# Two-layer graph network with experts: a landing signal for each result half, and zero rows held for the last step's sums

## The diff under test

Each half of the result buffer gets a semaphore of its own in each layer, which its indirect DMA raises at landing and which starts at 16 by a small transfer at the start. VectorE copies the row numbers into a holding tile, and waits for a half's last landing before it rewrites that half's row numbers and rows; GpSimd no longer waits. In the second layer, and after the last expert of the first, VectorE waits for both halves at the end of an expert. The signal that lets GpSimd write the zero rows (`ends`) is given after the last step's sums are loaded, no longer before that step. In the second layer's last step the last block's sum comes after the mixer's second product and norm, no longer between its two products. Between the layers the messages of a step are stored ahead of its node rows, and the node rows of the last two steps go in one store after all messages.

```diff
--- before.py
+++ after.py
@@ -60,7 +60,7 @@
 
 MID = {"rows": ((0, LO),), "heads": ((0, HI),), "norm": ((1, LO),), "hidden": ((1, HI),),
        "aggs": ((2, ALL),), "elu": ((3, LO),), "ranks": ((3, HI),)}
-LAST = {"heads": ((0, ALL),), "norm": ((1, ALL),), "hidden": ((2, ALL),)}
+LAST = {"heads": ((0, ALL),), "norm": ((1, ALL),), "sums": ((2, ALL),)}
 NQ, NL = NS + 1, 3
 ds = bass.ds
 
@@ -114,6 +114,7 @@
         agg_rows1 = nc.dram_tensor("agg_rows1", (N, D + 1), F32).ap()
         rows_x = nc.dram_tensor("rows_x", (N, D), F32).ap()
         sorted_in = nc.dram_tensor("sorted_in", (E0 * CAP, D + 1), F32).ap()
+        marks = nc.dram_tensor("marks", (4, D), F32).ap()
         expert_rows = nc.dram_tensor("expert_rows", (N, D), F32).ap()
         tile_min = nc.dram_tensor("tile_min", (TR, TC), F32).ap()
         tile_max = nc.dram_tensor("tile_max", (TR, TC), F32).ap()
@@ -158,7 +159,7 @@
         pos_cur = sb("pos_cur", [B, 2, G], I32)
         p_tab = sb("p_tab", [B, NB])
         p_cur = sb("p_cur", [B, G])
-        ids_next = sb("ids_next", [B, 2])
+        ids_next, ids_held = sb("ids_next", [B, 2]), sb("ids_held", [B, 2])
         ids_cur = sb("ids_cur", [B, 2], I32)
         cnt = sb("cnt", [B, E0])
         count = sb("count", [B, E0])
@@ -288,7 +289,7 @@
         k4_full, k4_used = sem("key4_full"), sem("keys_used")
         aggt_free, aggs_ready, aggs_in = sem("agg_rows_stored"), sem("step_aggs_stored"), sem("step_aggs_loaded")
         w_full, w_free = pair("expert_w_full"), pair("expert_w_free")
-        y_stored = pair("results_landed")
+        y_landed = [pair(f"results{layer}_landed") for layer in range(2)]
         unit_in = h_act + h_dve
         unit_done = h_free + ht_full
         xa_in, xa_used = sem("x_rows_loaded"), sem("x_rows_used")
@@ -300,8 +301,7 @@
         pos_full, scattered = sem("positions_made"), sem("rows_scattered")
         routes_full, tails_known, tails_stored, sorted_done = (
             sem(n) for n in ("routes_made", "tails_known", "tails_stored", "results_stored"))
-        xin_full, xin_free, yout_free = (
-            sem(n) for n in ("sorted_rows_loaded", "sorted_rows_used", "results_out"))
+        xin_full, xin_free = sem("sorted_rows_loaded"), sem("sorted_rows_used")
         yout_full, ids_full, ids_free = pair("results_full"), sem("next_ids_full"), sem("next_ids_free")
         fout_full, fout_free = sem("f_out_full"), sem("f_out_stored")
         nodes_full, nodes_stored, head_stored = sem("nodes1_full"), sem("nodes1_stored"), sem("nodes1_head_stored")
@@ -348,7 +348,7 @@
         def _(sp):
             for s in (rowa_free, rowx_free, aggt_free, q_free):
                 sp.sem_inc(s, 16)
-            for s in (xin_free, yout_free, ids_free):
+            for s in (xin_free, ids_free):
                 sp.sem_inc(s, 1)
 
             def sorted_rows(layer):
@@ -443,11 +443,12 @@
             for s in range(NS):
                 sp.dma_start(y_big[:, G * s:G * s + G, :], rows(expert_rows, s)).then_inc(step_got[s], 16)
             for s in range(NS):
-                sp.wait_ge(nodes_full, s + 1)
-                sp.dma_start(rows(rows_b[:, 0:D], s), h_big[:, G * s:G * s + G, :]).then_inc(
-                    head_stored if s < 3 else nodes_stored, 16)
                 sp.wait_ge(msg_full, s + 1)
                 sp.dma_start(rows(feat1, s), msg[s % 2]).then_inc(msg_stored[s % 2], 16)
+                if s < 3:
+                    sp.dma_start(rows(rows_b[:, 0:D], s), h_big[:, G * s:G * s + G, :]).then_inc(head_stored, 16)
+            sp.dma_start(rows_b[3 * G * B:, 0:D].rearrange("(i p) d -> p i d", p=B), h_big[:, 3 * G:, :]).then_inc(
+                nodes_stored, 16)
             sp.dma_start(by_part(rows_b[:, D:2 * D]), n_big).then_inc(nodes_stored, 16)
 
             sp.dma_start(wn[:, :, :], wview(a["L1_gnn_weight"])).then_inc(l_c, 16)
@@ -512,6 +513,10 @@
             pool.sem_inc(const_full, 1)
 
             pool.dma_start(sorted_in[0:1, :], pad_rows[0:1, :]).then_inc(scattered, 16)
+            for layer in range(2):
+                for i in range(2):
+                    k = 2 * layer + i
+                    pool.dma_start(marks[k:k + 1, :], pad_rows[0:1, 0:D]).then_inc(y_landed[layer][i], 16)
             take(pool, scratch_free)
             pool.iota(t_iot, [[1, NT]], base=0, channel_multiplier=0,
                       allow_small_or_imprecise_dtypes=True).then_inc(tile_iota, 1)
@@ -565,19 +570,16 @@
             def results_out(layer, e):
 
                 trips = pool.value_load(pair_tab[0:1, e:e + 1], min_val=1, max_val=MAXP)
-                first = pool.value_load(before_tab[0:1, e:e + 1], min_val=e, max_val=2 * N // PT + e)
-                with pool.Fori(0, trips) as t:
+                with pool.Fori(0, trips):
                     for i in range(2):
                         take(pool, yout_full[i])
                         rows_of = bass.IndirectOffsetOnAxis(ap=ids_cur[:, i:i + 1], axis=0)
                         if layer == 0:
                             pool.indirect_dma_start(expert_rows, rows_of, y_out[:, i, :], None, bounds_check=N - 1,
-                                                    oob_is_err=False).then_inc(y_stored[layer], 16)
+                                                    oob_is_err=False).then_inc(y_landed[0][i], 16)
                         else:
                             pool.indirect_dma_start(out, rows_of, y_out[:, i, :], None, bounds_check=N - 1,
-                                                    oob_is_err=False, compute_op=ALU.add).then_inc(y_stored[layer], 16)
-                    pool.wait_ge(y_stored[layer], pool.snap((first + t + 1) * 32))
-                    pool.sem_inc(yout_free, 1)
+                                                    oob_is_err=False, compute_op=ALU.add).then_inc(y_landed[1][i], 16)
 
             def expert_results(layer):
 
@@ -960,6 +962,7 @@
                     for j in range(JF):
                         last = mm(ps_y[i % 2][0:B, 0:D], ht[:, j, B * i:B * i + B], w2m[:, j, :], j == 0, j == JF - 1)
                     last.then_inc(y_dve[i % 2], 1)
+                beside("sums", b, plan)
 
             def graph(b, plan):
 
@@ -1161,8 +1164,12 @@
                 copy_turned(2)
                 units(0, JF, lambda j: b1_col[:, j:j + 1], ACT.Relu)
                 beside("hidden", b, plan)
-                step_ready()
+                if plan is MID:
+                    step_ready()
                 root(sd[:, :])
+                beside("sums", b, plan)
+                if plan is LAST:
+                    step_ready()
 
             def graph(b, plan):
                 root(sd[:, :])
@@ -1503,12 +1510,6 @@
                     chain(dve.tensor_copy(pos_cur[:, k, :], st[:, 4 + k, :]))
                 dve.sem_inc(pos_full, 1)
 
-            def ends():
-
-                chain(dve.tensor_copy(tail_tab[:, :], cnt[0:1, :]))
-                dve.sem_inc(tails_known, 1)
-                chain.restart()
-
             def routes():
 
 
@@ -1526,20 +1527,28 @@
                 chain(dve.tensor_copy(cnt[:, :], region[:, :]))
                 dve.sem_inc(routes_full, 1)
 
+            def ends():
+
+                chain(dve.tensor_copy(tail_tab[:, :], cnt[0:1, :]))
+                dve.sem_inc(tails_known, 1)
+                chain.restart()
+
             def experts(layer):
 
                 for e in range(E0):
                     trips = dve.value_load(pair_tab[0:1, e:e + 1], min_val=1, max_val=MAXP)
+                    first = dve.value_load(before_tab[0:1, e:e + 1], min_val=e, max_val=2 * N // PT + e)
 
                     dve.wait_ge(w_full[e % 2], loads(layer, e))
                     chain.restart()
-                    with dve.Fori(0, trips):
-
-                        take(dve, yout_free)
+                    with dve.Fori(0, trips) as t:
+
                         take(dve, ids_full)
-                        chain(dve.tensor_copy(ids_cur[:, :], ids_next[:, :]))
+                        chain(dve.tensor_copy(ids_held[:, :], ids_next[:, :]))
                         dve.sem_inc(ids_free, 1)
                         for i in range(2):
+                            dve.wait_ge(y_landed[layer][i], dve.snap((first + t + 1) * 16))
+                            dve.tensor_copy(ids_cur[:, i:i + 1], ids_held[:, i:i + 1])
                             take(dve, y_dve[i])
                             chain(tt(y_out[:, i, :], ps_y[i][0:B, 0:D], be[:, e % 2, :], ALU.add))
                             dve.sem_inc(y_free[i], 1)
@@ -1547,12 +1556,15 @@
                         chain.restart()
 
                     dve.sem_inc(w_free[e % 2], 1)
+                    if layer == 1 or e == E0 - 1:
+                        for i in range(2):
+                            dve.wait_ge(y_landed[layer][i], dve.snap((first + trips + 1) * 16))
+                            chain(dve.tensor_copy(ids_held[0:1, i:i + 1], ones[0:1, 0:1]))
+                        chain.restart()
 
```

(7 more changed lines are left out.)

## The program it belongs to

```python
def reference(x, src, dst, edge_weight, ...):
    xn = _layernorm(x, axis=-1)
    x = x + _L0_gnn_ref(xn, src, dst, edge_weight, ...) + _L0_mix_ref(xn[None], ...)[0]
    x = x + _L0_ffn_ref(_layernorm(x, axis=-1)[None], ...)[0]      # best of 8 experts, H=1024
    xn = _layernorm(x, axis=-1)
    x = x + _L1_gnn_ref(xn, src, dst, ...) + _L1_mix_ref(xn[None], ...)[0]
    x = x + _L1_ffn_ref(_layernorm(x, axis=-1)[None], ...)[0]      # sum of the best 2 of 8, H=512
    return x
```

## Baseline

| what | value |
|---|---|
| time, median of 3 (lowest to highest) | 3760.94 us (3758.91 to 3763.25) |
| the profiled execution's own time | 3755.32 us |
| its span in the profile | 3753.6 us |
| granted TensorE clock, mean of the span | 0.754 |
| busy: TensorE, weight loads | 72%, 53% |
| busy: GpSimd, VectorE, ScalarE | 63%, 29%, 13% |
| expert results out, first layer | 34 indirect DMAs, 1606.1 to 1835.7 us |
| expert results out, second layer | 60 indirect DMAs, 3430.3 to 3747.4 us |
| zero rows | 16 transfers of 878.4 KB, median 17.9 us from issue to landing |

### One profiled run, no edit

One profiled execution on the slowest core, in us unless ns is written; L12 is line 12 of the kernel. 1 busy time (PEld: TensorE's weight loads), 2 busy tenths in 40 slices (PEclk: granted clock), 3 DMA queues, 4 the chain that ended last, 5 costly groups with the idle time before them and its releaser, 6 DMA issues.

```text
span 3753.6 us, 36443 instructions
## 1 busy us (share of the span) xinstructions
PE 2703.4 (72%) x9839; PEld 1997.6 (53%) x9840; DVE 1099.5 (29%) x3529; ACT 494.6 (13%) x1086; POOL 2379.1 (63%) x1962
## 2 busy tenths in 40 slices
PE   0689796796797885599548767767686786755786
PEld 0355575574575674388425445545464454434665
DVE  4444433313233322100223323433333323321000
ACT  0112010010010100233211101101110010102222
POOL 0678887887788875122148788878787787732444
PEclk9889776676676676699758777767686676667889
DMA  3544533433333434222253353434333343342333
GB/s 104 136 125 126 153 98 82 109 88 88 101 86 94 108 82 113 67 64 65 74 158 102 94 145 86 119 78 110 92 93 106 86 113 91 84 118 41 80 69 55
DMA packets 354903, 364.43 MB, mean 97 GB/s; under 512 B 203633, under 2 KB 282412, under 8 KB 354783
## 3 DMA queue, kind: packets, MB, share of 16 engines
q0 software_dynamic: 270976, 270.76, 29.5%
q1 hardware_dynamic: 77307, 86.00, 7.3%
q10 hardware_dynamic: 6500, 6.41, 0.6%
HBM read 291.95 MB, written 71.28 MB: 97 GB/s over the span
## 4 chain that ended last, share of the span: by engine, by line
POOL 23%; PE 9%; issue 8%; another core or an unknown queue 4%; DMA 3%; DVE 2%; POOLq 1%; SPq 1%; ACT 0%; DVEq 0%; ACTq 0%
POOL xg L541 21%; PE bank L645 8%; DMA xg<-feat,idx_cur 2%; POOL sorted_in L597 1%; PE bank L651 1%; DMA feat<-arena 1%; POOL xg L547 0%; DMA out_rows<-arena,ids_cur 0%; POOLq L532 0%; DVE arena L1229 0%; SPq L447 0%; DVE oh L1351 0%; SPq L450 0%; DVE bn L1212 0%
## 5 line engine op out<-in xcount | busy, mean ns | idle before, releaser
L541 POOL DMA_INDIRECT xg<-feat,idx_cur x1600 | 1970.3, 1231 | 569.9 <-issue 433.9
L645 PE MATMUL bank<-xg,oh 125*125 125x256 f32 (+1 forms) x3324 | 1085.9, 482 | 533.3 <-DMA xg<-feat,idx_cur 431.2
L645 PEld LDWEIGHTS bank<-xg,oh 125*125 125x125 f32 x3324 | 738.3, 234 | 856.6 <-DMA xg<-feat,idx_cur 606.2
L651 PE MATMUL bank<-ident,arena 125*128 125x125 f32 x700 | 174.8, 381 | 352.4 <-remote 237.0
L645 PE MATMUL bank<-t,w_h 128*128 128x250 f32 (+1 forms) x1184 | 329.7, 432 | 14.7 <-remote 8.0
L651 PEld LDWEIGHTS bank<-ident,arena 125*128 125x128 f32 x700 | 104.5, 190 | 421.4 <-issue 419.0
L1351 DVE TENSOR_SCALAR oh<-iota,dst_cur 125x125 f32<-125x125 f32 x800 | 190.1, 354 | 425.2 <-PE bank L645 415.5
L645 PEld LDWEIGHTS bank<-t,w_h 128*128 128x128 f32 x1184 | 231.9, 201 | 110.0 <-issue 58.9
L1348 DVE TENSOR_SCALAR oh<-iota,dst_cur,w_cur 125x125 f32<-125x125 f32 x800 | 232.2, 430 | 131.5 <-PE bank L645 121.3
L645 PE MATMUL bank<-w_exp,arena 128*125 128x256 f32 x1024 | 253.2, 408 | 0.0
L645 PE MATMUL bank<-arena 125*125 125x25 bf16 (+2 forms) x1000 | 230.9, 390 | 17.2 <-DVE arena L1488 17.2
(11 more groups left out here) (255 smaller groups left out, 2239.3 us busy)
## 6 DMA issues: line engine op xcount, KB each, us to landing
xg<-feat,idx_cur POOLq DMA_INDIRECT x1600
sorted_in<-pad_rows POOLq DMA_DIRECT2D x16, 878.4 KB, 17.9
arena<-sorted_in SPq DMA_DIRECT2D x49, 251.0 KB
arena<-rows_b SPq DMA_DIRECT2D x5, 1875.0 KB
w_exp<-in_L_ffn_Wd POOLq DMA_DIRECT2D x8, 1024.0 KB
w_exp<-in_L_ffn_W POOLq DMA_DIRECT2D x16, 512.0 KB
arena<-in_x SPq DMA_DIRECT2D x10, 625.0 KB
feat<-arena SPq DMA_DIRECT2D x10, 625.0 KB
```

What stands on the lines that cost most here:

```text
L541: pool.indirect_dma_start(xg[:, s, 0:D], None, feat, bass.IndirectOffsetOnAxis(ap=idx_cur[g % 2][:, s:s + 1], axis=0)).then_inc(xg_full[s ...
L645: return pe.matmul(o, w, r, start=first, stop=last, skip_group_check=not check)
L651: return pe.transpose(ps[:, at:at + n], src, ident[0:n, 0:n])
```

## A guess before measuring

The prediction took the second expert layer to be bound by its result buffers, not TensorE. Its savings, 55 + 12 + 17 + 10 = 94 us, gave a forecast of 3668 us, range 3638 to 3702.

## On the chip

| | before | changed |
|---|---|---|
| median (lowest to highest) | 3759.93 us (3758.45 to 3763.25) | 3668.94 us (3668.23 to 3669.23) |
| span of the profiled execution | 3753.6 us | 3667.5 us |
| granted TensorE clock, mean | 0.754 | 0.754 |

What follows compares the result with a forecast made beforehand.

Steps and rivals of the forecast that it cites:

- The second expert layer: Second layer's experts: a signal per half cuts a trip from 10.3 to 8.3 us, 314 us to 257; 55 us counted.
- The rival: Second expert layer, from the follow-ups: early return of row numbers is the gain; joint wait then at most 3680 us; no chance given.
- The first expert layer: First layer's experts: already bound by TensorE, so the change gives nothing.
- The stores between the layers: Between the layers: two node-row stores of 5.3 us leave the queue ahead of the last message; gathers begin about 12 us earlier.
- The first layer's last step: First layer's end: load of the sums, without zero rows filling the queues, takes 5 to 6 us; minus 17 us.
- The second layer's last step: Second layer's end: sums near 3325, not 3350.94; zero rows, some 60 us, end near 3387, after positions are ready; 10 us.
- The sum: Whole kernel: 55 + 12 + 17 + 10 = 94 us saved.
- its four terms: Whole kernel: second expert layer 55, stores between the layers 12, first layer's last step 17, second layer's last step 10 us.

## Afterwards

### Why the prediction was right

The main cause of the measured gain is that each half of the experts' result buffer waits for its own landing. With both landings awaited ahead of either half, and all else as in the changed kernel, the time went from 3668.9 to 3717.0 us, which is 48 of the 91 us; with the signals alone on top of the kernel before it was 3703.2 us against 3763.7.

- **The second expert layer, forecast 55 us: measured 55.4.** The forecast read a loop: second half issued, landed 6.05 us later, first half issued 1.99 us after that, 10.3 us a trip with the 2.3 us between the halves. With the joint wait taken out the 2.3 us leave the loop, and a trip should come to about 8, beside TensorE's own 8. In the trace after, a trip whose first half waits for its own landing takes 7.97 us, the median trip 8.1 in place of 10.7, and the layer 267.0 us in place of 322.4. From the first issue to the last it went from 316.2 to 261.7 us, where the forecast had 314 and 257 (its 257 is 29 distances of 8.3 us and the borders, though it speaks of 30 trips). The rival, that the row numbers handed back early let the next rows load sooner, is small: with them handed back late the layer took 2 to 4 us more than in kernels with the same code there, and with them early but the wait joint it was only 8.5 us shorter than before. The joint wait put back 46.9 of the 55.4 us.
- **The first expert layer, forecast none: measured none.** It took 228.7 us before and after; TensorE is busy for 227 of the 229 us of this stretch in both.
- **The stores between the layers, forecast 12 us: measured 10.3.** Two stores of 5.3 us no longer stand ahead of the last message, and the gathers began that much sooner. Two times 5.3 is 10.6; for the rest of the 12 no row was given. With the old order that stage took 10.7 us more, though that kernel as a whole lost 18 us, of which 8 are not settled.
- **The first layer's last step, forecast 17 us: measured 11.9 at the first expert result.** The mechanism was right and the term too large. The load of the sums shared the DMA engines with zero rows, and 22.9 us passed from its issue to TensorE's next work; without them VectorE had it after 7.8 us, not the 5 to 6 that were assumed without a row, so TensorE went on 14.3 us sooner. Another 2.4 us were lost on the way to the first result. With the zero rows early again that result came 14.0 us later.
- **The second layer's last step, forecast 10 us: measured 7.4.** The sums came 24.1 us sooner after the last gather (17.9 in place of 42.0). The forecast did not say where: 19.2 us came from the store of the last sum, from which to the issue of the load it took 22.3 us beside zero rows and 3.1 without (24.2 with the zero rows early again), and 4.5 from the load itself. But the zero rows, held until then, took 60.6 us from their first issue to the scatter, 16.9 us after the positions were ready. That wait was forecast, from zero rows of about 60 us. Three more kernels with this code in that step took 116.4 to 118.2 us for it, so the gain is 4 to 7 us.
- **The sum, forecast 94 us: the medians differ by 91, the profiled spans by 86.** In the traces the last steps and the stores came to 29.6 us where 39 were forecast, and 1.0 us came in the other stages; the largest term, the experts', was met. The parts are those of the profiled executions, and that of the kernel before was 4.6 us faster than its median. That the total came within 3 us of the forecast is partly luck, as three of its four terms were too large, by 9.4 us together. In single executions a stage can also move without a change of its code: in a kernel that differs from the changed one only in the experts' waits, the first expert result came 8.6 us later.

The two parts in the second layer's last step, the zero rows held back and the last sum moved behind the mixer's second product, work only together. Before, that step took 122.2 us from the last gather to the first expert result. With the zero rows held but the last sum left between the mixer's products it took 134.7, because VectorE came to the signal late and the zero rows ended later still; with the sum moved but the zero rows early it took 124.2, because the sums then came 43.9 us after the last gather. Together it was 114.8.

In the trace before, the first layer's last load of the sums, issued 2.5 us after the first zero rows, was used 22.9 us later. The fourth and fifth zero transfers, issued at 1458.8 and 1460.6, landed only 23.7 and 31.7 us after their issue, when TensorE already had the sums (1478.53), and the sixth was issued 37 us after the load. So the load was slowed and not held to the end of them.

```profile
1453.12 9.37 POOL L606 DMA_DIRECT2D sorted_in<-pad_rows  x5
...
1492.82 5.57 POOL L606 DMA_DIRECT2D sorted_in<-pad_rows  x3 [30.33 <-issue]
```

That the load went on among them agrees with the Trainium skill, "DMA: Bandwidth & Descriptors", section "Queues, rings and completion order": an engine takes turns, packet by packet, among the queues that have work for it. The same page, section "Why a DMA increments its semaphore by 16 and not by 1", asks for a semaphore for each transfer in flight, since a shared count can be filled by parts of the later one. No run here shows such an early pass: the kernel before shared one count, but waited for both halves.

### What to carry to other kernels

Where two halves of a buffer share one release, read the loop as second issue, landing, next first issue: the distance between the issues is in it, and a signal for each half takes that out. What is left here is the loop of one half's own landing, 7.97 us in the trip shown, for which VectorE still waits 43 times in 60, with TensorE's close below it (7.31 us from one trip to the next where it does not wait). A bulk transfer that only has to be done by a later point should be timed from both ends: released too early it slows the loads on the path, released too late its own length becomes the path, as the 60 us of zero rows did here.

### What the runs showed of the hardware beyond that

TensorE's clock took part in the second expert layer. In the kernel before, a product after a wait of some 4 us ran slow. Timeline before, a turn of the rows after a wait, then two products of 16 matmuls each:

```profile
3621.26 1.09 PE L651 MATMUL bank<-ident,arena 125*128 125x125 f32 x4 [4.42 <-remote]
...
3622.15 6.02 PE L645 MATMUL bank<-w_exp,arena 128*125 128x256 f32 x16
...
3628.01 3.54 PE L645 MATMUL bank<-t,w_exp 128*128 128x250 f32 x16
```

The first product took 6.02 us, where the same one took 3.62 in the trips shown of the changed kernel, whose TensorE did not wait ahead of it. The granted clock, as a share of 2.4 GHz, was 0.50 over the turn after the wait, which is the lower level of 1.2 GHz, 0.59 over the first product and 1.00 over the second. Over the layer the granted clock was 0.89 before, 0.95 after, and 0.90 with the joint wait, and TensorE's busy time 242.3, 224.7 and 236.0 us for the same products. How much of the 55.4 us this is worth by itself was not separated.
